# The five programs' block ends without GpSimd's drain

### What does this kernel compute?

```python
h = jax.nn.silu(jnp.einsum('ecd,edf->ecf', xe, W1)) * jnp.einsum('ecd,edf->ecf', xe, W3)
ye = jnp.einsum('ecf,efd->ecd', h, W2)
yp = ye[experts, jnp.minimum(pos_safe, cap - 1)]
...
out = jnp.zeros((T, D), x.dtype).at[tokens].add(wk[:, None] * yp)
return out.reshape(B, S, D)
...
h = h + _L0_ffn_ref(_layernorm(h, axis=-1), L0_ffn_Wr, L0_ffn_W1, L0_ffn_W3, L0_ffn_W2)
```

### What does the change do?

The block is entered with an option that leaves out the drain with which GpSimd's program ends. The meeting of the five engines stays, and so do the drains of the other four and SP's waits at lines 921 to 927.

```diff
-        block = ctx.enter_context(nc.Block())
+        block = ctx.enter_context(nc.Block(no_gpsimd_drain=True))
```

### What does the profiler show before the change?

How to read it: one execution, slowest core, us unless ns; L and a number is a source line. 1 busy time by engine, 2 the same in 40 slices (tenths; PEclk the granted TensorE clock), 3 DMA queues, 4 the chain that set the end, 5 groups by cost and what they waited for, 6 DMA issues and landing times.

```text
span 600.5 us, 13878 instructions
## 1 busy us (share of the span) xinstructions
PE 566.9 (94%) x4844; PEld 529.9 (88%) x4844; DVE 377.7 (63%) x986; ACT 333.2 (55%) x889; POOL 335.2 (56%) x392
## 2 busy tenths in 40 slices
PE   6999999999989999869999999999999999999993
PEld 5897798789868867668999999999999999999992
DVE  4857865888757878754637649458275484583640
ACT  4688785577657776514636537266274472662520
POOL 5434323222844875661496759675776686757323
PEclk9999998999979999959999999999999999999997
DMA  8992301210211211235362651824607417243003
GB/s 294 255 316 77 123 10 56 76 55 28 96 50 37 85 34 45 85 101 186 104 151 69 209 92 34 242 22 132 159 8 220 78 45 231 22 115 41 4 9 41
DMA packets 44890, 60.61 MB, mean 101 GB/s; under 512 B 4577, under 2 KB 33185, under 8 KB 44833
## 3 DMA queue, kind: packets, MB, share of 16 engines
q1 hardware_dynamic: 37152, 50.02, 26.7%
q0 software_dynamic: 7680, 9.86, 9.7%
HBM read 41.82 MB, written 18.05 MB: 100 GB/s over the span
## 4 chain that ended last, share of the span: by engine, by line
PE 84%; DVE 6%; issue 2%; DMA 2%; ACT 2%; SPq 1%; POOL 1%; DVEq 0%; POOLq 0%; ACTq 0%
PE ps L1950 48%; PE ps L1997 15%; PE ps L2171 3%; PE ps L2185 3%; PE ps L1992 3%; PE ps L2130 2%; PE ps L2166 2%; PE ps L1971 1%; PE ps L2200 1%; DMA sb_gnw<-in_L_attn_g_norm_w 1%; PE ps L2146 1%; PE ps L2178 1%; DVE sb_att L1719 1%; DMA sb_h<-in_txt 1%; PE ps L2096 1%
## 5 line engine op out<-in xcount | busy, mean ns | idle before, releaser
L1950 PE MATMUL ps<-sb_xe_hi,sb_rounded 128*128 128x256 f32 (+1 forms) x1024 | 207.4, 297 | 1.0 <-DVE sb_xe_lo L1910 1.0
L1950 PEld LDWEIGHTS ps<-sb_xe_hi,sb_rounded 128*128 128x128 f32 x1024 | 165.9, 190 | 1.2 <-DVE sb_xe_lo L1910 1.2
L1950 PE MATMUL ps<-sb_xe_lo,sb_rounded 128*128 128x320 f32 (+1 forms) x512 | 151.5, 296 | 0.0
L1950 PEld LDWEIGHTS ps<-sb_xe_lo,sb_rounded 128*128 128x128 f32 x512 | 96.9, 189 | 0.0
L1997 PE MATMUL ps<-sb_rounded,sb_h_hi 128*128 128x256 f32 x512 | 94.3, 285 | 0.0
L1460 DVE TENSOR_TENSOR sb_dec<-ps,sb_gate 128x256 f32<-128x256 f32 (+1 forms) x121 | 55.2, 456 | 56.1 <-ACT sb_gate L1164 53.3
L1164 ACT ACTIVATE sb_gate<-ps 128x256 f32<-128x256 f32 (+1 forms) x121 | 49.1, 406 | 67.5 <-PE ps L1950 66.5
L998 POOL DMA_INDIRECT out_rows<-sb_att,sb_s_token x40 | 61.8, 1545 | 29.4 <-DVE sb_att L1471 23.0
L1997 PEld LDWEIGHTS ps<-sb_rounded,sb_h_hi 128*128 128x128 f32 x512 | 78.2, 188 | 0.0
L1490 DVE TENSOR_TENSOR sb_h_lo<-sb_dec,sb_h_hi 128x256 fp32r<-128x256 f32 x128 | 71.8, 561 | 4.2 <-ACT sb_h_hi L1425 3.8
L1997 PE MATMUL ps<-sb_rounded,sb_h_lo 128*128 128x256 f32 x256 | 71.9, 281 | 0.0
(11 more groups left out here) (224 smaller groups left out, 1132.9 us busy)
## 6 DMA issues: line engine op xcount, KB each, us to landing
sb_raw<-in_L_ffn_W SPq DMA_DIRECT2D x16, 512.0 KB
sb_x_in<-in_L_ffn_W SPq DMA_DIRECT2D x16, 512.0 KB
sb_x_in<-in_x SPq DMA_DIRECT2D x14, 512.0 KB, 5.4
xe_rows<-sb_xr SPq DMA_DIRECT2D x3, 1457.5 KB, 10.4
sb_att<-xe_rows SPq DMA_DIRECT2D x32, 132.5 KB, 2.2
sb_xn<-in_L_ffn_W SPq DMA_DIRECT2D x8, 512.0 KB, 3.9
sb_h<-in_L_ffn_W SPq DMA_DIRECT2D x8, 512.0 KB, 4.7
out_rows<-sb_h SPq DMA_DIRECT2D x16, 128.0 KB, 1.7
```

What stands on the lines that cost most here:

```text
L1950: ins = pe.matmul(out_ap, lhs, rhs, start=(first and i == 0), stop=(last and i == n - 1))
```

### How long did it take before?

| | us |
|---|---|
| time, median of 3 runs | 603.79 |
| lowest and highest of them | 600.67 and 606.45 |
| the profiled execution's own time | 602.32 |
| its span | 600.5 |
| PE busy | 566.9 |
| POOL busy | 335.2 |

### What did the forecast say?

PE, busy 94%, bounds the body; POOL's DRAIN holds the block's end. Dropping it makes SP last, 600.3 - 596.1 = 4.2 us less, so 603.79 - 4.2 = 599.6 us, range 596.5 to 605.0.

### Did it help?

The kernel now needs 0.64% less time.

By the medians the change takes 4.3 us off the kernel: 599.28 us over 14 runs (596.59 to 602.68), against 603.54 us over 14 runs of the kernel before (600.3 to 607.06). The estimate of the ratio, which isn't the quotient of the two medians (0.9929), is 0.9936, with a 95% interval from 0.9913 to 0.9960, which is 3.9 us: the kernel is faster, and by less than the 1% named ahead. The forecast was 599.6 us.

The account below looks back on a forecast made before the run.

Parts of the forecast that it names:

- the 1% named ahead: About 1%, 6.0 us, taken as what a measurement can tell from no change; over 1% faster had 0.18.
- What bounds the end: At line 454 the engines' meeting waits for POOL's DRAIN until 600.3; without it SP comes last at 596.1.
- The sum, -4.2 us: At the block's end, 600.3 - 596.1 = 4.2 us less, giving 599.6 us on the median's level; chance 0.66.
- The 0.7 us that might have been won on the landing: Upper bound if the running drain delays the last addition's landing, 3.8 - 3.1 us; nothing was taken for it.
- what is behind the meeting: From the drain's end at 600.3 to the span's end at 600.5, 0.2 us, said to stay as it is.
- Time outside the span: Execution time minus span: 1.8 us if the drain was pure loss, 6.0 if the wait moved, 9 or more if done later.
- The first rival: POOL's work goes on after the block and is awaited outside the span: time stays 603.8 us; 0.21 for no change.
- The third: The option leaves line 454 with its 8585 ns DRAIN: time stays 603.8 us; counted within the 0.21 for no change.
- The second rival: A closing step behind the block does the drain's work from 596.3: 3.1 to 4.4 us slower; chance 0.13.
- division of the 8.6 us into parts: POOL's final DRAIN: 1.3 us beside the last addition, 2.2 beside its landing, 5.1 after all data is in place.
- The rule that spoke against the change: Skill pages put runtime drains around every kernel; a second POOL drain behind the block could return the 4.2 us.
- The chances: Forecast 0.66, no change 0.21, slower 0.13; against the 1% mark: faster 0.18, same 0.77, slower 0.05.

### Why was the prediction right, step by step?

*What bounds the end.* Right. The row of 8585 ns at line 454 was the last arrival, SP was the next, and nothing else took the place of the drain. In the profile after SP's DRAIN is still 0.8 us behind its first branch at line 738 (595.8 to 596.6), and the meeting ends 0.3 us behind it.

*The sum, -4.2 us.* Right in size: measured -4.3 by the medians, -3.9 by the ratio, -4.2 at the end of the span by the profiles. The 0.7 us that might have been won on the landing were rightly left at nothing (3.8 us in both). That the median meets the forecast to 0.3 us is closer than runs that spread over 6 us could promise. One small term was missed. The price of what is behind the meeting was taken as unchanged, 0.2 us; but arriving is now an instruction of its own, so from SP's DRAIN at 596.6 POOL's first semaphore instruction comes at 596.7 and the end at 596.9, 0.1 us more than the 0.2 allowed. The span forecast, 596.3, was measured as 596.9; the body's 0.6 us in that execution and this 0.1 are the difference.

*Time outside the span.* It was named as the test between the rivals: 1.8 us, 6.0 or over 9. It came out at 2.0 in the profiled execution. In the runs of the two kernels that were timed beside each other it is 2.01 in the median for the changed kernel (7 runs) and 1.88 for the kernel before (22 runs). But the 22 fall into two groups, 14 from 1.80 to 1.94 and 8 from 2.25 to 2.46; the means are 1.99 and 2.02, and so no run shows that anything came back.

*The first rival, the wait only moves.* (The third, that the option changes nothing, falls with the row of 8585 ns, which is gone.) The first falls twice: nothing came back outside the span, and the drain started 12 us late still took 7262 ns, so there was no work under way that something could wait for. The argument given for it, that the drain begins beside its own engine's unfinished addition, didn't hold: the drain is issued then, and its work begins when the addition ends, since 8585 ns less those 1.3 us are the 7.3 that it takes without them.

*The second rival, the work is only done later.* Its picture of the drain was right and its conclusion wrong. The drain does go through what the transfers left behind, at 82 ns each where the prediction divided 8585 by 88 and had 98 or, without the 1.3 us beside the last addition, 7.3 us for all. But nothing asks for it again in the time that is measured, neither outside the span (2.0 us) nor in the launch's drain (169 ns). What is done between two executions, outside that time, no run shows, and the profile doesn't say what ran ahead of it. The prediction's division of the 8.6 us into parts beside the addition, beside the landing and after it was misleading in this: the landing at 595.2 had no part in the length, 593.0 + 7.3 = 600.3 is all work.

*The rule that spoke against the change.* Time outside the span stays at 2.0 us, so no drain within the measured time takes what the block's drain took. The Trainium skill's page VectorE: DVE Perf Modes, section The DRAIN you can't avoid, tells of runtime drains of some 12 ns around every kernel. No row here shows such a drain; if POOL has one within those 2.0 us, it doesn't go through the 88 transfers.

*The chances.* The forecast had 0.66, and within 1% had 0.77; both came true. The 1% is wide for an end of 4 us: with 14 runs of each kernel the interval reaches some 0.25% either way, and 0.6 to 0.7% is told from nothing.

### What carries over to other kernels?

A block's end waits for the last of its engines, and what the last one does there is neither on the timeline nor in the chain: where the chain ends well before the span, read the source line of the block's end. GpSimd's drain is paid here by the number of transfers that GpSimd issued since its last drain. From that an estimate follows: a kernel with a handful of them gains nothing from leaving it out, and one with many gains about 82 ns for each beyond what the next engine's arrival hides; here that was (596.1 - 593.0) / 0.082, some 37 transfers. In every kernel here SP waits for every one of those transfers; no run shows what leaving the drain out does where no other engine waits. Drains spread through the body, at places where GpSimd has time, brought the same here and keep the one at the end.

### What did the runs show of the hardware?

GpSimd's drain takes 82 ns for each transfer that GpSimd issued since the last drain, plus some 50 to 80 ns: 3344 ns for 40, 6606 for 80, 7262 for 88, 542 for 6, 47 for none. That the 88 had landed some 12 us before makes no difference (7262 ns, against 7337 just behind the landing), nor do the kind, the rows and the bytes of the transfers tried (6606 ns with 40 indirect or 40 plain ones). It does this only when a drain is issued, and behind GpSimd's own queued work (0.6 us behind the splits that end at 382.5); by the one row that tells, it also waits for the last landing (595.4 behind 595.2). SP, which issues over a hundred transfers in the same span by the profile's DMA issues, drains in 13 ns. One case is off by more than the rest: 48 transfers, in the three kernels with a drain between the stretches, took 4.2, 4.3 and 4.2 us, 0.1 to 0.3 more than 82 + 48 x 82; no run here says why.
